# Graph layer and top-2 mixture of experts on one core: expert tiles with fewer than 128 new rows, run from the third step on, and own products made ahead

## The chip, the core and the metric

The kernel runs on one core of one Trainium2 chip. Its engines are PE (TensorE), DVE (VectorE), ACT (ScalarE), POOL (GpSimd) and SP (SyncE), which here only issues DMAs. The metric is the device time of one execution in microseconds; lower is better.

## The reference

`x` has 3,125 rows of 256. A graph layer gathers 50,000 edges, sorted by destination, and a mixture of eight experts takes the two best experts of each row. Everything is float32.

```python
xn = layernorm(x)
agg = segment_sum(edge_weight[:, None] * (xn @ w_nbr)[src], dst)
x1 = x + agg + xn @ w_own + bias
z = layernorm(x1)
top_p, top_idx = top_k(softmax(z @ Wr + br), 2)
w = top_p / top_p.sum()
xe = layernorm(z) * ln_g[e] + ln_b[e]
y[e] = gelu(xe @ W1[e] + b1[e]) @ W2[e] + b2[e]
out = x1 + sum of w * y[e] over the row's two experts
```

## The kernel before

The rows, with 32 rows of padding in front, make 25 row tiles of 128 (`NT`); the edges make 49 groups (`NG`) of eight chunks of 128 edges. Two groups belong to a row tile.

**Start.** SP loads the index tables and `x`. DVE and ACT normalise `x` and SP writes the result to the table `tab` in HBM, five parts through three buffers. Meanwhile POOL gathers the chunks of the first three groups from the raw `x`, since `tab` is not there yet; DVE takes their statistics (`raw_stats`, `raw_scales`), ACT scales them (L813), and then DVE makes their one-hot matrices `S` (`one_hot`, L553).

**Steps.** Step `i` of 24 (a 25th follows apart) does this, each engine in a written order:

- POOL issues the gathers of groups `2i` and `2i + 1` from `tab`, one indirect DMA a chunk (`gathers`, L306); between the halves of the first it writes the rows of tile `i - 2` to its experts' buckets (`to_buckets`, two indirect DMAs, L351), and it adds finished expert rows to the output (`add_rows`, an accumulating indirect DMA, L363). The gathers run three groups ahead of PE (`RING`).
- PE adds up each group by sixteen products with `S` (`group`, L949), makes the row tile's own and neighbour products (`own_transpose`, `products`, L970 and L973), and routes the tile before it: `z_transpose`, `logits` (L990), and `ranks` (L999, L1000), which counts the rows that each expert has so far.
- DVE adds groups to `agg`, forms x1 and z (`x1_and_z`), takes the two best experts (`route`, which ends with `so_far`), turns ranks to bucket rows (`places`, ends with `place_i`, L690) and chooses the next expert tiles (`next_tile`).
- ACT copies PE's transposes, scales, and applies gelu.

**Expert tiles.** `next_tile` takes the expert with the most waiting rows; a tile is always 128 rows of its bucket (`next_row` advances by 128). Nothing is chosen before step `LEAD` = 6, when so many rows wait that a full tile is certain. From step 6 on each step runs two tiles, and one tile is: SP loads 1.16 MB of first-layer weights (`weights`) and 128 bucket rows (`tokens`), PE transposes the rows (`rows_t`, L1009), ACT scales them, PE does the first layer (`layer1`, L1022), ACT gelu, PE the second layer (`layer2`, L1038), DVE adds the bias and weighs the rows (`rows_back`, L720 to L723), POOL adds them to the output. In PE's order of a step `logits` stands behind `layer2(a - 1)` and `ranks` behind `layer1(a)`.

**Tail.** Behind the loop come the last two row tiles' routing and the remaining tiles; up to tile 48 (`SURE` = 49) they are certain. Whether tiles 49 to 55 (`MT` = 56) are used is known only at run time: each engine reads `tile_used`. On PE this is a recursion, `tiles_from` (L1086 to L1098), whose untaken branches stand behind all the nested ones. On POOL it is a row of tests (L397). The rest of each expert's last tile is filled with pad rows, which POOL writes behind the last bucket write (L391).

## Time and profile before

| | us |
|---|---|
| median of 3 runs | 820.72 (819.41 to 825.72) |
| the profiled execution | 825.27 |
| its span, first to last instruction | 823.4 |
| PE busy | 675.9 (82%) |
| POOL busy | 519.0 (63%) |
| DVE busy | 440.4 (53%) |
| ACT busy | 239.2 (29%) |

All durations below are of the profiled execution. A matrix product of float32 appears as two matmul records, so a group's sixteen products are x32.

### The profile page before, as it was taken

What the parts mean: (1) busy time and instruction counts of PE and PEld (TensorE: products, weight loads), DVE (VectorE), ACT (ScalarE), POOL (GpSimd) and SP (SyncE); (2) the same over time, 40 slices, a digit from 0 to 9 for tenths busy, and PEclk for the clock granted to TensorE, in tenths of its full rate; (3) what the DMA queues carried; (4) which work ended last, traced back from release to release, by engine and by line L of the source; (5) the groups of instructions that cost most, each with busy time, mean ns of one, the idle gap of its engine ahead of it and who ended that gap; (6) DMA issues with size and microseconds to landing.
All of it is one profiled execution on the core that took longest, in us unless ns stands there. A gap on an engine that the chain in (4) does not pass through costs nothing. (4 is left out here: it accounts for less than half of the span.)

```text
span 823.4 us, 15248 instructions
## 1 busy us (share of the span) xinstructions
PE 675.9 (82%) x4670; PEld 636.2 (77%) x4670; DVE 440.4 (53%) x2294; ACT 239.2 (29%) x726; POOL 519.0 (63%) x529
## 2 busy tenths in 40 slices
PE   0056647678998999989999999989998987999982
PEld 0046646668998998889888998889888976999971
DVE  7556655656565655655666556674667365441100
ACT  4451111112332333223332233222322233434330
POOL 7526777777677777777777777777777724222220
PEclk9998877889999999999999999999999998999995
DMA  9805665377557665775577556774677446666630
GB/s 298 293 23 189 213 215 160 110 237 239 162 161 229 225 194 141 227 237 164 167 227 238 188 153 219 237 220 138 205 235 229 131 136 199 213 193 193 200 87 7
DMA packets 57011, 155.08 MB, mean 188 GB/s; under 512 B 10784, under 2 KB 34848, under 8 KB 49248
## 3 DMA queue, kind: packets, MB, share of 16 engines
q1 hardware_dynamic: 27840, 88.16, 31.0%
q0 software_dynamic: 29088, 65.89, 28.9%
q8 instruction: 43, 0.70, 0.3%
q14 instruction: 40, 0.33, 0.1%
HBM read 132.85 MB, written 21.16 MB: 187 GB/s over the span
## 5 line engine op out<-in xcount | busy, mean ns | idle before, releaser
L306 POOL DMA_INDIRECT G<-tab,idx x368 | 354.1, 962 | 132.9 <-issue 111.2
L949 PE MATMUL ps_agg<-S,G 128*128 128x128 f32 x1568 | 214.2, 299 | 86.7 <-DMA G<-tab,idx 43.8
L949 PEld LDWEIGHTS ps_agg<-S,G 128*128 128x128 f32 x1568 | 204.2, 212 | 91.4 <-DMA G<-tab,idx 48.0
L870 ACT ACTIVATE hid_t<-ps_h,wx 128x128 f32<-128x128 f32 x416 | 118.9, 368 | 319.9 <-PE ps_h L1022 319.9
L1038 PE MATMUL ps_o<-w_sb,hid_t 128*128 x832 | 195.3, 389 | 5.0 <-issue 5.0
L1022 PE MATMUL ps_h<-xe_t,wx 128*128 128x128 f32 x1664 | 195.8, 276 | 0.9 <-issue 0.9
L1022 PEld LDWEIGHTS ps_h<-xe_t,wx 128*128 128x128 f32 x1664 | 192.4, 192 | 2.8 <-issue 1.2
L1038 PEld LDWEIGHTS ps_o<-w_sb,hid_t 128*128 128x128 f32 x832 | 159.0, 196 | 27.1 <-issue 6.6
L363 POOL DMA_INDIRECT out<-y,y_idx x52 | 83.8, 1612 | 101.5 <-DMA out<-y,y_idx 44.4
L553 DVE TENSOR_SCALAR S<-iota_f,rel,wgt_sb 128x128 f32<-128x128 f32 x392 | 129.0, 363 | 1.4 <-issue 1.4
L720 DVE TENSOR_TENSOR y<-ps_o,wx 128x256 f32<-128x256 f32 x52 | 22.1, 425 | 176.0 <-PE ps_o L1038 147.4
L351 POOL DMA_INDIRECT buckets<-zrow,place_i x50 | 49.6, 992 | 46.5 <-DVE place_i L690 29.1
L858 ACT ACTIVATE xe_t<-ps_t,wx 128x128 f32<-128x128 f32 x104 | 42.5, 469 | 120.1 <-PE ps_t L1009 120.1
L571 DVE TENSOR_TENSOR agg<-agg,ps_agg 128x128 f32<-128x128 f32 x48 | 13.8, 287 | 59.6 <-PE ps_agg L949 58.9
L594 DVE TENSOR_SCALAR root<-root,vs 128x1 f32<-128x1 f32 x150 | 40.9, 273 | 3.0
L834 ACT ACTIVATE z_t<-ps_z 128x256 f32<-128x256 f32 x25 | 9.6, 383 | 81.1 <-PE ps_z L981 81.1
L841 ACT ACTIVATE zrow<-z,nmr,root 128x256 f32<-128x256 f32 x50 | 27.3, 600 | 10.3 <-DVE nmr L631 10.3
L970 PE MATMUL ps_x<-wown_sb,own_t 128*128 128x256 f32 x100 | 26.2, 384 | 4.5 <-issue 3.8
L306 POOL DMA_INDIRECT G<-x,idx x24 | 23.5, 980 | 7.2 <-issue 7.2
L598 DVE SCALAR_TENSOR_TENSOR root<-root 128x1 f32<-128x1 f32 x150 | 24.2, 161 | 5.2
L610 DVE TENSOR_TENSOR xs<-xs,ps_x 128x256 f32<-128x256 f32 x25 | 10.5, 422 | 30.5 <-PE ps_x L973 30.5
L999 PE MATMUL ps_x<-so_far,ones 128*128 128x16 f32 x50 | 9.0, 257 | 20.3 <-DVE so_far L663 20.3
(119 smaller groups left out, 551.6 us busy)
## 6 DMA issues: line engine op xcount, KB each, us to landing
wx<-W1x SPq DMA_DIRECT2D x52, 1158.0 KB
w_sb<-W SPq DMA_DIRECT2D x8, 1024.0 KB, 6.9
xe<-buckets SPq DMA_DIRECT2D x52, 129.0 KB, 4.9
G<-tab,idx POOLq DMA_INDIRECT x368
xs<-x SPq DMA_DIRECT2D x5, 640.0 KB, 9.1
tab<-wx SPq DMA_DIRECT2D x5, 640.0 KB, 7.7
out<-xs SPq DMA_DIRECT2D x25, 128.0 KB
buckets<-pad POOLq DMA_DIRECT2D x8, 129.0 KB, 2.5
```

The source lines that it names most:

```text
L306: pool.indirect_dma_start(out=to, out_offset=None, in_=rows, in_offset=bass.IndirectOffsetOnAxis(ap=at, axis=0)).then_inc(done, 16)
L351: pool.indirect_dma_start(out=buckets, out_offset=bass.IndirectOffsetOnAxis(ap=place_i[:, 2 * b + k:2 * b + k + 1], axis=0), in_=zrow[:, ( ...
L363: pool.indirect_dma_start(out=out, out_offset=bass.IndirectOffsetOnAxis(ap=y_idx[:, k:k + 1], axis=0), in_=y[:, k * D:(k + 1) * D], in_off ...
L553: last = dve.tensor_scalar(S[:, s * P:(s + 1) * P], iota_f[:, :], rel[:, c:c + 1], wgt_sb[:, c:c + 1], ALU.is_equal, ALU.mult)
L594: n = step(dve.tensor_scalar(r[:, 4:5], r[:, j + 1:j + 2], r[:, j + 1:j + 2], v[:, j + 1:j + 2], ALU.mult, ALU.mult))
L841: last = act.activation(zrow_v[:, t % 2, k, 0:D], z[:, :], ACT.Identity, bias=nmr[:, :], scale=root[:, 8 + 5:8 + 6])
L858: last = act.activation(xe_t[:, (k * KD + d) * P:(k * KD + d + 1) * P], ps_t[:, 0, d * P:(d + 1) * P], ACT.Identity, bias=wx[:, w * WX + A ...
L870: act.activation(hid_t[:, (k * KH + j) * P:(k * KH + j + 1) * P], ps_h[:, j // 4, j % 4 * P:(j % 4 + 1) * P], ACT.Gelu, bias=wx[:, w * WX ...
L949: last = pe.matmul(ps_agg[:, g % 2, d * P:(d + 1) * P], G[:, s * D + d * P:s * D + (d + 1) * P], S[:, s * P:(s + 1) * P], start=(k == 0 an ...
L970: pe.matmul(ps_x[:, 0, 0:D], own_t[:, d * P:(d + 1) * P], wown_sb[:, d * D:(d + 1) * D], start=(d == 0), stop=False)
L1022: last = pe.matmul(ps_h[:, j // 4, j % 4 * P:(j % 4 + 1) * P], wx[:, at:at + P], xe_t[:, (k * KD + d) * P:(k * KD + d + 1) * P], start=(d ...
L1038: last = pe.matmul(ps_o[:, 0, 0:D], hid_t[:, (k * KH + j) * P:(k * KH + j + 1) * P], w2_sb[:, ds(e * (KH * D) + j * D, D)], start=(j == 0) ...
```

## The change

`next_tile` now takes as many rows as wait, up to 128: `fresh` is that number, `next_row` advances by it, and the tile is read from 128 rows that end at the last new one. The rows in front of the new ones are old rows or, at the start of a bucket, pad rows; `is_new` is 0 for them, so `rows_back` adds nothing for them. Buckets therefore begin 128 rows later, and the pad rows in front of them are written by SP at the start and no longer by POOL at the end. `LEAD` is 3, so tiles run from step 3 on, and `MT` grows to 63.

For row tiles 3 to 14 (`AHEAD`) the own product `x @ w_own` is made in steps 0 to 2, four a step: ACT writes the normalised rows, PE transposes them into `ps_t` (`ahead_transpose`), ACT copies, PE multiplies into `ps_o` (`ahead_product`), and DVE adds bias and product to `xs` (`ahead_add`). `own_transpose`, `own_copy` and the own half of `products` then do nothing for these tiles.

The staging of `tab` has five buffers, so its waits for earlier writes go. DVE's one-hots of the first three groups stand between the raw statistics. All second-layer weights are loaded by step 2. In PE's steps the groups are cut in two halves, `logits` and `ranks` stand earlier, and PE's tail tests each tile by itself.

```diff
-    NXG = 3
...
-    LEAD = 6
+    LEAD = 3
     EARLY = 2 * (NT + 1 - LEAD)
     FIRST = EARLY - 4
     SURE = -(-2 * N // P)
-    MT = (2 * N + E * (P - 1)) // P
+    LEFT = E * (P - 1)
+    MT = EARLY + (LEFT + 2 * P + LEFT) // P
...
+    AHEAD = range(LEAD, 5 * LEAD)
...
-        return min((a + LEAD + 2) // 2, NT - 1)
+        return min(a // 2 + LEAD - 2, NT - 1)
...
+            for e in range(E):
+                sp.dma_start(buckets[e * BUCKET:e * BUCKET + P, :], pad[:, :]).then_inc(pads_out, 16)
...
+                for e in range(3 * i + 1, min(3 * i + 4, E)):
+                    out_weights(e)
...
+            dve.wait_ge(wgt_in, 16)
             for g in range(RING):
                 if g:
                     dve.wait_ge(raw_stat, g)
                 raw_stats(g)
+                for k in range(CG):
+                    if k == 2:
+                        raw_scales(g)
+                    one_hot(g, k)
             dve.wait_ge(small_in, 5 * 16)
...
+            def ahead_add(t):
+                n = t - AHEAD[0]
+                at = xs[:, t * D:(t + 1) * D]
+                dve.wait_ge(ahead_ready, n + 1)
+                m = step(dve.tensor_tensor(at, at, bias_sb[:, :], ALU.add))
+                dve.wait_ge(ahead_done, n + 1)
+                after(m)
+                dve.tensor_tensor(at, at, ps_o[:, 0, 0:D], ALU.add).then_inc(ahead_added, 1)
...
+                n = step(dve.tensor_tensor(key[:, :], waiting[:, :], next_row[:, :], ALU.subtract))
+                after(n)
+                n = step(dve.tensor_reduce(most[:, :], key[:, :], AX.X, ALU.max))
+                after(n)
+                m = step(dve.tensor_scalar(fresh_i[:, :], most[:, :], float(P), None, ALU.min))
+                n = step(dve.tensor_scalar(hot[:, :], key[:, :], most[:, :], None, ALU.is_equal))
+                m = step(dve.tensor_copy(fresh[:, :], fresh_i[:, :]))
+                after(n)
+                n = step(dve.tensor_tensor(at_e[:, :], hot[:, :], next_row[:, :], ALU.mult))
+                m = step(dve.scalar_tensor_tensor(out=next_row[:, :], in0=hot[:, :], scalar=fresh[:, :],
+                                                  in1=next_row[:, :], op0=ALU.mult, op1=ALU.add))
+                after(n)
+                n = step(dve.tensor_reduce(at_f[:, :], at_e[:, :], AX.X, ALU.add))
+                dve.tensor_scalar(is_new[:, a:a + 1], pid[:, :], fresh[:, :], float(P), ALU.add, ALU.is_ge)
+                after(n)
+                n = step(dve.tensor_scalar(tile_row[0:1, a:a + 1], at_f[0:1, :], fresh[0:1, :], float(-P),
+                                           ALU.add, ALU.add))
+                after(n)
+                after(m)
...
+                dve.tensor_scalar(at, at, back[:, D + 1:D + 2], is_new[:, a:a + 1], ALU.mult, ALU.mult).then_inc(m_y, 1)
...
+                for b in range(EARLY + 4 + 3 * (a - FIRST - 1), min(EARLY + 7 + 3 * (a - FIRST - 1), MT)):
...
+            def ahead_copy(t):
+                n = t - AHEAD[0]
+                act.wait_ge(ahead_tr, n + 1)
+                if n:
+                    act.wait_ge(ahead_done, n)
+                act.activation(ahead_t, ps_t[:, 0, 0:KD * P], ACT.Copy).then_inc(ahead_copied, 1)
+                if t + 2 in AHEAD:
+                    ahead_own_rows(t + 2)
...
+            def ahead_transpose(t):
+                n = t - AHEAD[0]
+                pe.wait_ge(ahead_ready, n + 1)
+                if n:
+                    pe.wait_ge(ahead_copied, n)
+                for d in range(KD):
+                    last = pe.transpose(ps_t[:, 0, d * P:(d + 1) * P],
+                                        ahead_rows[:, n % 2 * D + d * P:n % 2 * D + (d + 1) * P], ident[:, :])
+                last.then_inc(ahead_tr, 1)
+            def ahead_product(t):
+                n = t - AHEAD[0]
+                pe.wait_ge(ahead_copied, n + 1)
+                if n:
+                    pe.wait_ge(ahead_added, n)
+                for d in range(KD):
+                    last = pe.matmul(ps_o[:, 0, 0:D], ahead_t[:, d * P:(d + 1) * P], wown_sb[:, d * D:(d + 1) * D],
+                                     start=(d == 0), stop=(d == KD - 1))
+                last.then_inc(ahead_done, 1)
...
+                ahead = ahead_of(i)
+                for t in ahead[0:1]:
+                    ahead_transpose(t)
+                group(2 * i, range(CG // 2))
+                for t in ahead[0:1]:
+                    ahead_product(t)
+                if i >= 1:
+                    z_transpose(i - 1)
+                group(2 * i, range(CG // 2, CG))
+                if i >= 1:
+                    logits(i - 1)
+                for t in ahead[1:2]:
+                    ahead_transpose(t)
+                    ahead_product(t)
                 if a is not None:
                     rows_t(a)
-                if i >= 1:
-                    z_transpose(i - 1)
                 if a:
                     layer2(a - 1)
                 if i >= 1:
-                    logits(i - 1)
+                    ranks(i - 1)
+                for t in ahead[2:3]:
+                    ahead_transpose(t)
                 if a is not None:
                     layer1(a)
+                own_transpose(i)
+                if a is not None:
                     rows_t(b)
-                own_transpose(i)
-                if i >= 1:
-                    ranks(i - 1)
-                group(2 * i + 1)
+                group(2 * i + 1, range(CG // 2))
+                for t in ahead[2:3]:
+                    ahead_product(t)
+                for t in ahead[3:4]:
+                    ahead_transpose(t)
+                group(2 * i + 1, range(CG // 2, CG))
                 if a is not None:
                     layer2(a)
                 products(i, i)
-                if a is not None:
+                if b is not None:
                     layer1(b)
+                for t in ahead[3:4]:
+                    ahead_product(t)
             z_transpose(NT - 2)
+            logits(NT - 2)
             own_transpose(NT - 1)
-            group(NG - 1)
-            products(NT - 1, NT - 2)
+            group(NG - 1, range(CG // 2))
+            ranks(NT - 2)
+            group(NG - 1, range(CG // 2, CG))
+            rows_t(FIRST)
+            products(NT - 1, NT - 1)
             layer2(FIRST - 1)
-            pe.wait_ge(x1_ready, NT)
-            logits(NT - 2)
-            rows_t(FIRST)
             layer1(FIRST)
-            ranks(NT - 2)
             z_transpose(NT - 1)
-            layer2(FIRST)
             logits(NT - 1)
             rows_t(FIRST + 1)
+            layer2(FIRST)
             ranks(NT - 1)
             layer1(FIRST + 1)
...
-            def tiles_from(a):
-                if a == MT:
-                    layer2(a - 1)
-                    return
+            def used(a):
                 pe.wait_ge(tile_ready, a + 1)
-                with pe.If(pe.value_load(tile_used[0:1, a:a + 1], min_val=0, max_val=1)):
-                    rows_t(a)
-                    layer2(a - 1)
+                return pe.value_load(tile_used[0:1, a:a + 1], min_val=0, max_val=1)
+            with pe.If(used(SURE)):
+                rows_t(SURE)
+            layer2(SURE - 1)
+            for a in range(SURE, MT):
+                with pe.If(used(a)):
                     layer1(a)
-                    tiles_from(a + 1)
-                with pe.Else():
-                    layer2(a - 1)
-            tiles_from(SURE)
+                    if a + 1 < MT:
+                        with pe.If(used(a + 1)):
+                            rows_t(a + 1)
+                    layer2(a)
```

On DVE and ACT the calls stand in the matching order: in steps 0 to 2 the four `ahead_add` come behind `add_group(2i)`, behind `route`, behind `places` and at the step's end; behind the loop `route` and `places` of tile 23 come before the last group. On POOL `to_buckets(NT - 2)` comes two `add_rows` earlier.

PE in steps 0 and 1, before: groups (`ps_agg`), own rows and own products (`ps_z`, first `ps_x`), neighbour products, then tile 0's routing up to its ranks (`so_far`).

```order
L949 MATMUL ps_agg<-S,G 128x128 x16
L959 MATMUL ps_z<-ident,xn_t 128x128 x2
L949 MATMUL ps_agg<-S,G 128x128 x16
L970 MATMUL ps_x<-wown_sb,own_t 128x256 x2
L973 MATMUL ps_x<-wnbr_sb,agg 128x256 x2
L949 MATMUL ps_agg<-S,G 128x128 x16
L981 MATMUL ps_z<-ident,z 128x128 x2
L990 MATMUL ps_x<-wr_sb,z_t 128x8 x2
L959 MATMUL ps_z<-ident,xn_t 128x128 x2
L999 MATMUL ps_x<-so_far,ones 128x16
```

The same engine and place now, from the first row of step 0 to the second group; `ps_t` and `ps_o` from `hid_t` are the ahead transposes and products.

```order
L1019 MATMUL ps_t<-ident,hid_t 128x128 x2
L1007 MATMUL ps_agg<-S,G 128x128 x8
L1029 MATMUL ps_o<-wown_sb,hid_t 128x256 x2
L1007 MATMUL ps_agg<-S,G 128x128 x8
L1019 MATMUL ps_t<-ident,hid_t 128x128 x2
L1029 MATMUL ps_o<-wown_sb,hid_t 128x256 x2
L1019 MATMUL ps_t<-ident,hid_t 128x128 x2
L1041 MATMUL ps_z<-ident,xn_t 128x128 x2
L1007 MATMUL ps_agg<-S,G 128x128 x8
L1029 MATMUL ps_o<-wown_sb,hid_t 128x256 x2
L1019 MATMUL ps_t<-ident,hid_t 128x128 x2
L1007 MATMUL ps_agg<-S,G 128x128 x8
```

A transpose of ahead rows now stands in front of the first group, and two products and three pairs of transposes lie between the first group and the end of the second.

POOL from the middle of step 3 to step 5, before: gathers (`G`) and bucket writes.

```order
L306 DMA G<-tab,idx 128x256 x16
L351 DMA buckets<-zrow,place_i 33024x258 x2
L306 DMA G<-tab,idx 128x256 x16
L351 DMA buckets<-zrow,place_i 33024x258 x2
L306 DMA G<-tab,idx 128x256 x16
```

The same place now; `out` is the accumulating write of expert rows.

```order
L319 DMA G<-tab,idx 128x256 x16
L363 DMA buckets<-zrow,place_i 33024x258 x2
L319 DMA G<-tab,idx 128x256 x12
L375 DMA out<-y,y_idx 3328x256
L319 DMA G<-tab,idx 128x256 x4
L363 DMA buckets<-zrow,place_i 33024x258 x2
L319 DMA G<-tab,idx 128x256 x4
L375 DMA out<-y,y_idx 3328x256
```

The accumulating writes begin three steps earlier, at the end of step 4 instead of 7.

PE at the tiles that may be unused, before: first layer, the test of the next tile, its transposes, second layer (which begins with `tile_e`).

```order
L1022 MATMUL ps_h<-xe_t,wx 128x128 x16
L1091 TENSOR_LOAD tile_used
L1091 ISA x2
L1091 COMPARE_AND_BRANCH
L1009 MATMUL ps_t<-ident,xe 128x128 x2
L1031 TENSOR_LOAD tile_e
```

The same place now.

```order
L1197 TENSOR_LOAD tile_used
L1197 ISA x2
L1203 COMPARE_AND_BRANCH
L1111 MATMUL ps_h<-xe_t,wx 128x128 x16
L1197 TENSOR_LOAD tile_used
L1197 ISA x2
L1206 COMPARE_AND_BRANCH
L1098 MATMUL ps_t<-ident,xe 128x128 x2
L1206 UNCONDITIONAL_BRANCH
```

There are two tests a tile now, and the second layer follows the transposes in either case, so the branch of the last used tile passes over two transposes alone; before, it went to a second layer behind all nested bodies.

## Rows read from the trace of the kernel before

**Rows 1.** The page: the span and its number of instructions.

```profile
span 823.4 us, 15248 instructions
```

**Rows 2.** Stretches: length; PE, PEld, DVE, ACT, POOL busy; PEclk, DMA share, GB/s.

```profile
197.00:658.00 461.00, 432.42 (x3101) 410.89 (x3100) 270.44 (x1410) 138.07 (x439) 348.17 (x339) 0.97 0.64 198
658.00:701.00 43.00, 34.21 (x222) 30.57 (x221) 25.18 (x145) 12.57 (x39) 14.43 (x17) 0.92 0.53 170
701.00:798.00 97.00, 97.00 (x678) 91.63 (x677) 24.34 (x145) 39.95 (x134) 22.40 (x15) 1.00 0.63 185
```

**Rows 3.** Groups by line: `x`count, busy us, mean ns, idle us before; POOL.

```profile
L306 POOL DMA_INDIRECT G<-tab,idx x368 | 354.1, 962 | 132.9 <-issue 111.2 <-PE ps_agg L949 21.4 <-ACT zrow L841 0.3
...
L363 POOL DMA_INDIRECT out<-y,y_idx x52 | 83.8, 1612 | 101.5 <-DMA out<-y,y_idx 44.4 <-DVE y L723 29.2 <-issue 22.6
L351 POOL DMA_INDIRECT buckets<-zrow,place_i x50 | 49.6, 992 | 46.5 <-DVE place_i L690 29.1 <-issue 11.9 <-DMA buckets<-zrow,place_i 5.5
```

**Rows 4.** Chain that ended last, 640 to 660 us: start, length, what.

```profile
645.38 3.67 PE ps_h L1022 x32
...
649.83 3.67 PE ps_agg L949 x32
653.51 3.46 PE ps_o L1038 x16
656.96 0.86 PE ps_x L970 x4
```

**Rows 5.** Waits of POOL, 62 to 660 us: us, times, longest.

```profile
POOL buckets L351 <- DVE place_i L690: 17.0, 9, 4.5
```

**Rows 6.** POOL in order of time: start, us, instruction, idle before it.

```profile
56.14 0.95 POOL L306 DMA_INDIRECT G<-tab,idx  x1 [21.09 <-PE ps_agg L949]
...
75.54 0.99 POOL L351 DMA_INDIRECT buckets<-zrow,place_i  x1 [4.54 <-DVE place_i L690]
...
652.60 1.00 POOL L351 DMA_INDIRECT buckets<-zrow,place_i  x1 [1.99 <-DVE place_i L690]
```

**Rows 7.** ACT in order of time, 46 to 53 us.

```profile
46.84 4.04 ACT L813 ACTIVATE G<-G,nmr_r,rstd_r 128x256 f32<-128x256 f32 x8 [0.47 <-DVE nmr_r L488]
...
52.30 0.59 ACT L821 ACTIVATE xn_t<-xs,nmr_x,rstd 128x256 f32<-128x256 f32 x1
```

**Rows 8.** PE in order of time, 50 to 74 us.

```profile
50.51 5.36 PE L949 MATMUL ps_agg<-S,G 128*128 128x128 f32 x32 [42.88 <-DVE S L553]
...
73.14 0.61 PE L999 MATMUL ps_x<-so_far,ones 128*128 128x16 f32 x2 [5.21 <-DVE so_far L663]
```

**Rows 9.** Groups by line, as rows 3: an add of DVE.

```profile
L604 DVE TENSOR_TENSOR xs<-xs,bias_sb 128x256 f32<-128x256 f32 x25 | 10.4, 417 | 0.0
```

**Rows 10.** PE in order of time between loop and tail.

```profile
693.95 0.69 PE L1009 MATMUL ps_t<-ident,xe 128*128 128x128 f32 x2 [4.10 <-DMA xe<-buckets]
694.97 5.63 PE L1038 MATMUL ps_o<-w_sb,hid_t 128*128 x16 [0.33 <-issue]
```

**Rows 11.** PE in order of time at the end.

```profile
787.38 3.73 PE L1022 MATMUL ps_h<-xe_t,wx 128*128 128x128 f32 x32
...
794.62 3.73 PE L1022 MATMUL ps_h<-xe_t,wx 128*128 128x128 f32 x32
801.20 1.17 PE L1038 MATMUL ps_o<-w_sb,hid_t 128*128 x2 [2.85 <-issue]
804.08 5.26 PE L1038 MATMUL ps_o<-w_sb,hid_t 128*128 x14 [1.71 <-issue]
```

**Rows 12.** PE's branch in `tiles_from`: count, ns min/median/max, first and last start.

```profile
L1091 PEldq COMPARE_BRANCH  x4: 72/78/3355, 775.1 to 796.9; - x4
```

**Rows 13.** POOL's accumulating writes near the end, in order of time.

```profile
793.55 1.55 POOL L363 DMA_INDIRECT out<-y,y_idx  x1 [3.74 <-issue]
798.84 1.55 POOL L363 DMA_INDIRECT out<-y,y_idx  x1 [3.74 <-issue]
```

**Rows 14.** POOL's test of a used tile, L397.

```profile
L397 POOLq TENSOR_LOAD <-tile_used x7: 285/290/296, 792.1 to 816.5; - x7
```

More of the change, by code:

```diff
@@ L436, in _ @@
             step(dve.tensor_scalar(dst_row, dst_sb[:, :], float(FRONT), None, ALU.add))
[L438 to L439 removed]
+            for to, part in ((next_row, 0.0625), (bucket_key, 0.125)):
+                step(dve.scalar_tensor_tensor(out=to[:, :], in0=iota_e[:, 0:E], scalar=part, in1=bucket_at[:, :],
+                                              op0=ALU.mult, op1=ALU.add))
             step(dve.tensor_scalar(outside[:, 0:1], pid[:, :], float(FRONT), None, ALU.is_ge))
@@ L874, in _ @@
             own_rows(0)
+            for t in AHEAD[0:2]:
+                ahead_own_rows(t)
             for i in range(NT - 1):
                 a, b = tiles_of(i)
+                ahead = ahead_of(i)
+                for t in ahead[0:1]:
+                    ahead_copy(t)
+                if i >= 1:
+                    z_copy(i - 1)
                 if a is not None:
@@ L879, in _ @@
                 if i >= 1:
-                    z_copy(i - 1)
                     zn_of(i - 1)
-                if a is not None:
-                    gelu(a)
-                    scaled(b)
-                own_copy(i)
-                own_rows(i + 1)
+                for t in ahead[1:2]:
+                    ahead_copy(t)
                 if i >= 1:
@@ L889, in _ @@
                 if a is not None:
+                    gelu(a)
+                own_copy(i)
+                own_rows(i + 1)
+                for t in ahead[2:4]:
+                    ahead_copy(t)
+                if a is not None:
+                    scaled(b)
                     gelu(b)
@@ L933, in _, with group @@
                 pe.wait_ge(r_again, 16 * SLOTS)
+                pe.wait_ge(r_s, NT * NG + 1)
                 pe.sem_inc(carried, 1)
-            def group(g):
-                for k in range(CG):
+            def group(g, part=range(CG)):
+                for k in part:
                     c = g * CG + k
```

223 lines of the change are left out of this document (114 added, 109 removed).

## The prediction

> **What bounds the kernel now.** I read the span first: 823.4 us between the first and the last instruction [rows 1], 1.9 us less than the profiled execution's 825.27 us. The profiled execution lies 4.5 us above the median of 820.72 us, so I make the sum against 825.27 and carry the difference, not the level, to the median.
>
> The busy times by stretch come next [rows 2]. From 701 to 798 us PE is busy in every microsecond: this is the tail, where only expert tiles run. From 197 to 658 us, the steps with two expert tiles each, PE is busy 432 of 461 us, so something else holds it about 6% of the time. From 658 to 701 us, between the loop and the tail, PE stands still 8.8 of 43 us.
>
> What holds the loop is POOL, which writes the descriptors of every gather. A gather takes it 0.96 us and 0.30 us of issue, a write of bucket rows 0.99 + 0.30, an accumulating write of expert rows 1.61 + 0.30 [rows 3]. A step with tiles has 16, 2 and 2 of them: 20.2 + 2.6 + 3.8 = 26.6 us. A step without tiles has no accumulating writes: 22.8 us. PE's share of a step with tiles is 24.8 us at full clock: two groups at 3.67, two first layers at 3.67, two second layers at 3.46, 1.7 for the two pairs of products, and seven transposes, logits and ranks. Four of these fit between the first layer's end (649.05) and the group's start (649.83), 0.8 us; I take 1.6 for all, an estimate [rows 4]. So POOL leads by 1.8 us a step, and what POOL waits for is added to the time. Between 62 and 660 us that is one thing: the bucket places that DVE computes, 17.0 us in nine waits [rows 5]. One of 4.5 us comes before the first bucket write, one of 2.0 us at 652.60, between the halves of the last group of gathers [rows 6]; the other seven, 10.5 us, lie in the steps with tiles.
>
> **The change part by part.** I follow POOL to the start of the last group of gathers, and PE from there.
>
> *Start, +0.7 us.* DVE's one-hots move ahead of the last raw statistics, which frees ACT: its last scaling began at 46.84 because it came behind two others held by DVE [rows 7], and I put it 4 us earlier. But PE's first instruction in step 0 is now a transpose of ahead rows, and ACT writes those behind the last scaling (4.0 us), a table load and `own_rows(0)`. With two more activations of 0.6 us that is about 49.5 to 50.5 us, where PE's first group began at 50.51 [rows 8]. The first gather from `tab` at 56.14, after a wait of 21.1 us for that group [rows 6], stays where it is. Four of the eight 1 MB second-layer weights and the pad rows are now queued on SP right behind the `tab` writes, while the last raw gathers land. Bounds -5 and +4.
>
> *Steps 0 to 2, +5.8 us.* The twelve ahead products cost PE transposes and 0.86 us of products each, ACT one copy (0.6 at most, as for the same tile in rows 7), DVE two adds of 0.42 [rows 4, 9]. In front of the second group lie two products and three pairs of transposes, 3.7 us with their hand-offs; x1 of tile 0 comes 2.3 us later, and three ahead additions (0.84 us each) and a wait of about 1 us for one of them lie between it and the first place. PE stood still 5.2 us there, waiting for the routing [rows 8], but this is the very chain that POOL waits on, so nothing hides it: the first bucket write slips by 5.8 us. At the second I find about 2 us of slack. If everything were hidden: 0; if each of the twelve showed a whole turn: under the rivals.
>
> *Three more steps with tiles, +11.5 us.* Tiles run from step 3 instead of 6, so six more accumulating writes, 1.91 us each [rows 3], lie in POOL's loop. POOL has no gap there to put them in.
>
> *Place waits in the loop, -7.5 us.* The logits now come before `layer2(a - 1)` and the ranks before `layer1(a)`; before, 3.46 us of second layer and 3.67 us of first layer stood ahead of them [rows 4]. Places come some 3.5 us earlier against a mean wait of 10.5 / 7 = 1.5 us, and in steps 3 to 14 PE loses 0.86 + 0.22 us of own work. Of the 10.5 us I leave 3. The own work itself saves no time, because PE isn't the bound. Bounds -10.5 and 0. The last group of gathers thus starts 0.7 + 5.8 + 11.5 - 7.5 = 10.5 us later.
>
> *Tail, -21.7 us.* The reference's routing on its inputs gives the experts 754, 592, 1143, 550, 1517, 477, 429 and 788 rows. Rounded up to 128 that is 52 tiles, as the trace has (x52) [rows 3]. With the new rule (the expert with most waiting rows, up to 128 of them), taken over the 25 row tiles, 55 tiles come out; the first four hold 99, 94, 94 and 84 rows. The loop takes 42 instead of 36, so 13 instead of 16 are left. First layers of two successive tiles start at 787.38 and 794.62 [rows 11], so a tile is 7.24 us of PE; three fewer save 21.7.
>
> *Between loop and tail, -7.8 us.* PE stood still 8.8 us [rows 2], 4.1 us of it for the last bucket rows, and then ran a second layer in 5.63 instead of 3.46 us [rows 4, 10]; the granted clock was 0.92 on the mean there [rows 2]. That is 11.0 us. Now the last two tiles are routed before the first tail tiles run, which gives PE two first and two second layers to do meanwhile, and the eight pad writes leave POOL. I leave 3.2 us. Bounds -11.0 and 0.
>
> *Last tile, -6.4 us.* Behind the last first layer, PE branched to code far away: 3.36 us for that one branch [rows 12]; the second layer began 2.85 us late, stopped again for 1.71 us, and ended at 809.34, 11.0 us after the first layer (798.35), where a tile's transposes and second layer take 7.24 - 3.57 = 3.7 [rows 11]. Now only two transposes are jumped over. Against that, the last accumulating writes wait for each other and come 5.3 us apart [rows 13], so the last one would be about 0.9 us late. Bounds -7.3 and 0.
>
> *End, +2.9 us.* MT grows from 56 to 63, so behind the last used tile POOL tests eight flags instead of four. A test is a load of 0.29 us and three shorter instructions, about 0.72 us with their gaps (an estimate) [rows 14].
>
> Next-tile arithmetic grows by three small DVE operations a tile; DVE is busy 270 of 461 us in the loop [rows 2], which hides it. The pad rows move to SP at the start; they are needed by the first tile, 40 us behind them, and no gather from `tab` runs before 56.14 [rows 6].
>
> Sum: 10.5 - 21.7 - 7.8 - 6.4 + 2.9 = -22.5 us; 825.27 - 22.5 = 802.8 us for a profiled execution, and 820.72 - 22.5 = 798 us for the median.
>
> **A rule against the change.** On PE one branch took 3.36 us and the median of the four is 0.08 us [rows 12]; the long one was the only one that jumped. After the last used tile the new kernel jumps over eight bodies (first layer, transposes, second layer), after which all engines must still meet. The Trainium skill, Runtime: NRT & Kernel Launch, section Instruction fetch mechanics, says that a taken branch to a page that isn't loaded yet stalls until the page has been fetched; the long branch agrees with it. By that section's 256 instructions a page, eight bodies of some 125 instructions are four pages: an estimate of four stalls, 13 us, and +2 us at the end instead of 0.
>
> **Rivals.**
> *A, the ahead chain (slower).* Each of the twelve ahead products is a turn PE, ACT, PE, DVE, PE in engines that work in order. At PE's slow clock (first group 5.36 instead of 3.67 us [rows 4, 8], up to twice as long) a turn is 0.8 + 0.6 + 1.7 + 0.8 = 3.9 us. If none is covered, twelve cost 47 us where I count 6, and the time is 839 us. For it: POOL already waits in step 2. Against it: half groups of gathered rows lie between most transposes and products. It decides once POOL's waits for places in steps 2 to 4 pass 10 + 22.5 = 33 us.
> *B, PE ends last.* If each of the eight jumps costs 3.36 us and a test like POOL's 0.72, PE needs 33 us behind the last second layer. From the last second layer to the end of the span POOL's write, its landing, the tests and a drain take 823.4 - 809.3 = 14.1 us, and 17 with four more tests. +16: 814 us. Against it: other engines' jumps are short ones, and so may these be.
> *C, the loop keeps its waits.* PE is 1.8 us below POOL, and a fall of its clock costs more than that. All 10.5 us stay and the first steps lose 3 more: 798 + 7.5 + 3 = 808 us.
> *D, more tiles than 55.* Each costs 7.24 us: 805 us for one. The counts are exact, so this is unlikely.
>
> **Chances.** Forecast 0.58 (784 to 806), C 0.20, B 0.10, A 0.09 (821 to 839), D 0.03. The lower end takes the favourable bounds of the start, the waits and the junction (-4, -3, -3, and 4 less in the first steps); the upper holds C and B. 1%, about what a measurement tells from no change, is 8.2 us. Faster by more (below 812.5): forecast, C and D, 0.81. Within: B and the mild part of A, 0.12. Slower: the full A, 0.07.
>
> **What would show it.** Right: 55 tiles, 13 of them behind the last row tile; the bucket write of 652.60 coming 3 to 13 us later; the wait before the first bucket write near 10 us; PE still under 5 us between loop and tail; the last second layer under 5 us. Wrong: place waits over 33 us in the first steps (A), PE's drain ending after POOL's (B), loop steps of 27.2 us (C), other counts (D).

## The result, and the profile after

| | before | after |
|---|---|---|
| median of 4 runs, us | 821.62 (819.41 to 825.72) | 799.64 (798.74 to 799.92) |
| ratio after / before, 95% interval | | 0.9725 (0.9685 to 0.9765) |
| the profiled execution, us | 825.27 | 799.65 |
| its span, us | 823.4 | 797.7 |

The change makes the kernel 2.8% faster: 22.0 us between the medians, 25.6 us between the profiled executions (that of before lay near the slowest of its four). The forecast was 798 us from a sum of -22.5 us.

The three stretches that answer to [rows 2]: the steps with tiles, the junction between loop and tail, the tail with the end (columns as there).

```profile
138.00:658.00 520.00, 487.02 (x3563) 463.60 (x3562) 325.23 (x1773) 155.09 (x491) 401.43 (x389) 0.98 0.66 204
658.00:700.00 42.00, 39.10 (x270) 36.03 (x269) 28.15 (x168) 14.93 (x47) 20.00 (x18) 1.00 0.62 190
700.00:797.00 97.00, 80.20 (x552) 75.23 (x550) 28.51 (x197) 32.23 (x108) 18.74 (x12) 0.93 0.49 142
```

PE now stands still 2.9 us in the junction, where it was 8.8 us. The third row isn't full because the end lies in it.

POOL's groups, against [rows 3]:

```profile
L319 POOL DMA_INDIRECT G<-tab,idx x368 | 353.8, 961 | 136.4 <-issue 110.9 <-PE ps_agg L1007 24.5 <-ACT zrow L886 0.6
L375 POOL DMA_INDIRECT out<-y,y_idx x55 | 89.0, 1617 | 82.7 <-DVE y L752 67.0 <-issue 11.6 <-DMA out<-y,y_idx 4.1
L363 POOL DMA_INDIRECT buckets<-zrow,place_i x50 | 49.6, 992 | 36.6 <-DVE place_i L713 22.3 <-issue 14.3
```

55 accumulating writes stand for 55 tiles, as counted. One of each kind of DMA costs what it cost before (961, 1617 and 992 ns), so the prices of the sum held, and only numbers and waits changed. All of POOL's waits between 150 and 658 us, in the steps with tiles (us, times, longest), against [rows 5]:

```profile
POOL G L319 <- issue: 92.0, 302, 0.3
POOL buckets L363 <- issue: 11.6, 38, 0.3
POOL out L375 <- issue: 10.3, 34, 0.3
POOL out L375 <- DVE y L752: 1.2, 4, 0.3
POOL G L319 <- ACT zrow L886: 0.6, 2, 0.3
```

No row says `<- DVE place_i` any more. Every wait left is 0.3 us, the ordinary gap between two of POOL's DMAs, so the loop is POOL's queue alone. Four points of POOL in order of time, against [rows 6]:

```profile
59.54 0.95 POOL L319 DMA_INDIRECT G<-tab,idx  x1 [24.52 <-PE ps_agg L1007]
...
84.72 0.99 POOL L363 DMA_INDIRECT buckets<-zrow,place_i  x1 [10.38 <-DVE place_i L713]
...
658.19 0.99 POOL L319 DMA_INDIRECT G<-tab,idx  x1 [0.31 <-issue]
...
663.25 1.00 POOL L363 DMA_INDIRECT buckets<-zrow,place_i  x1 [0.30 <-issue]
```

The first gather comes 3.4 us later than before and the first bucket write 9.2 us. The last group of gathers begins at 658.19 us. Before, it began here:

```profile
645.86 0.99 POOL L306 DMA_INDIRECT G<-tab,idx  x1 [0.30 <-issue]
```

That is 12.3 us later. The bucket write between its halves moved by only 10.65 us (652.60 to 663.25), because before it had a wait of 1.99 us in front, which is gone. What comes ahead of the first gather: the last raw statistics on DVE, first before and then after,

```profile
39.73 1.40 DVE L478 BATCH_NORM_STATS2 stat_r<-G 128x6 f32<-128x256 f32 x4 [4.22 <-DMA G<-x,idx]
```

```profile
42.26 1.40 DVE L485 BATCH_NORM_STATS2 stat_r<-G 128x6 f32<-128x256 f32 x4 [6.98 <-DMA G<-x,idx]
```

then ACT and PE after, against [rows 7, 8]:

```profile
45.18 4.04 ACT L837 ACTIVATE G<-G,nmr_r,rstd_r 128x256 f32<-128x256 f32 x8 [0.50 <-DVE nmr_r L495]
...
51.13 1.08 ACT L846 ACTIVATE hid_t<-xs,nmr_x,rstd 128x256 f32<-128x256 f32 x2
```

```profile
51.77 0.69 PE L1019 MATMUL ps_t<-ident,hid_t 128*128 128x128 f32 x2 [44.14 <-ACT hid_t L846]
52.25 3.62 PE L1007 MATMUL ps_agg<-S,G 128*128 128x128 f32 x16
55.66 1.82 PE L1029 MATMUL ps_o<-wown_sb,hid_t 128*128 128x256 f32 x4
57.32 1.95 PE L1007 MATMUL ps_agg<-S,G 128*128 128x128 f32 x16
```

PE waits 44.1 us for the ahead rows in `hid_t`; only then does its first group run, cut in two by an ahead product of 1.82 us.

At the other end, the chain that ended last, as in [rows 4], up to the last group of the loop on PE: the last gather that PE waits for and the half group that uses it, first before and then after.

```profile
630.62 6.85 DMA G<-tab,idx
...
637.51 3.63 PE ps_agg L949 x16
```

```profile
643.00 4.79 DMA G<-tab,idx
...
647.84 2.05 PE ps_agg L1007 x16
...
658.42 3.57 PE ps_agg L1007 x32
```

The stretches of these two half groups, before and after (columns as in [rows 2]; the granted clock is the third number from the end):

```profile
637.50:641.10 3.60, 3.59 (x18) 3.59 (x19) 0.13 (x2) 0.00 (x0) 2.83 (x3) 0.53 0.53 167
```

```profile
647.80:649.90 2.10, 2.06 (x19) 2.06 (x19) 0.46 (x3) 0.00 (x0) 1.59 (x2) 1.00 0.48 135
```

The last two tiles on PE, against [rows 11]:

```profile
765.77 3.73 PE L1111 MATMUL ps_h<-xe_t,wx 128*128 128x128 f32 x32
...
773.01 3.73 PE L1111 MATMUL ps_h<-xe_t,wx 128*128 128x128 f32 x32
776.59 3.62 PE L1128 MATMUL ps_o<-w_sb,hid_t 128*128 x16
```

The end of the chain that ended last, and the branches and tests of the tail, against [rows 12 to 14] (count, ns min/median/max, first and last start):

```profile
780.24 0.42 DVE y L749
...
781.39 1.56 POOL out L375
```

```profile
L1203 PEldq COMPARE_BRANCH  x14: 71/208/1791, 735.3 to 789.0; - x14
```

```profile
L405 POOLq TENSOR_LOAD <-tile_used x14: 283/288/308, 744.1 to 790.9; - x14
```

The last second layer follows its first layer at once. The last of POOL's 14 tests begins at 790.9 us, 9.5 us behind the start of the last write; the eight tests of unused tiles are what the end now holds.

### The profile page after: what moved, and what is told of

The parts are those of the page before. It is cut to its first block and busy times, and to the rows that moved or that the text cites. A ratio compares the mean times of both kernels' runs of the same rounds, so it can differ in the third digit from the quotient of the medians.

```text
span 797.7 us, 16073 instructions
## 1 busy us (share of the span) xinstructions
PE 676.3 (85%) x4820; PEld 638.7 (80%) x4820; DVE 470.6 (59%) x2564; ACT 251.2 (31%) x756; POOL 519.4 (65%) x524
## 5 line engine op out<-in xcount | busy, mean ns | idle before, releaser
L1007 PE MATMUL ps_agg<-S,G 128*128 128x128 f32 x1568 | 201.6, 287 | 37.1 <-DMA G<-tab,idx 37.1
L917 ACT ACTIVATE hid_t<-ps_h,wx 128x128 f32<-128x128 f32 x440 | 125.5, 368 | 339.1 <-PE ps_h L1111 339.1
L1007 PEld LDWEIGHTS ps_agg<-S,G 128*128 128x128 f32 x1568 | 193.3, 202 | 41.6 <-DMA G<-tab,idx 41.4
L1111 PE MATMUL ps_h<-xe_t,wx 128*128 128x128 f32 x1760 | 208.6, 277 | 0.0
L1111 PEld LDWEIGHTS ps_h<-xe_t,wx 128*128 128x128 f32 x1760 | 204.8, 193 | 1.7
L1128 PEld LDWEIGHTS ps_o<-w_sb,hid_t 128*128 128x128 f32 x880 | 164.0, 191 | 20.6 <-issue 0.4
L375 POOL DMA_INDIRECT out<-y,y_idx x55 | 89.0, 1617 | 82.7 <-DVE y L752 67.0
L363 POOL DMA_INDIRECT buckets<-zrow,place_i x50 | 49.6, 992 | 36.6 <-DVE place_i L713 22.3
L1019 PE MATMUL ps_t<-ident,hid_t 128*128 128x128 f32 x24 | 5.0, 293 | 44.1 <-ACT hid_t L846 44.1
L1057 PE MATMUL ps_x<-wnbr_sb,agg 128*128 128x256 f32 x100 | 25.8, 380 | 0.2 <-DVE agg L585 0.2
L752 DVE TENSOR_SCALAR y<-y,xe,is_new 128x256 f32<-128x256 f32 x55 | 24.1, 437 | 0.0
## 6 DMA issues: line engine op xcount, KB each, us to landing
w_sb<-W SPq DMA_DIRECT2D x8, 1024.0 KB, 10.7
```

The source lines that it names most:

```text
L363: pool.indirect_dma_start(out=buckets, out_offset=bass.IndirectOffsetOnAxis(ap=place_i[:, 2 * b + k:2 * b + k + 1], axis=0), in_=zrow[:, ( ...
L375: pool.indirect_dma_start(out=out, out_offset=bass.IndirectOffsetOnAxis(ap=y_idx[:, k:k + 1], axis=0), in_=y[:, k * D:(k + 1) * D], in_off ...
L917: act.activation(hid_t[:, (k * KH + j) * P:(k * KH + j + 1) * P], ps_h[:, j // 4, j % 4 * P:(j % 4 + 1) * P], ACT.Gelu, bias=wx[:, w * WX ...
L1007: last = pe.matmul(ps_agg[:, g % 2, d * P:(d + 1) * P], G[:, s * D + d * P:s * D + (d + 1) * P], S[:, s * P:(s + 1) * P], start=(k == 0 an ...
L1057: last = pe.matmul(ps_x[:, 0, 0:D], agg_v[:, t % 3, d, :], wnbr_sb[:, d * D:(d + 1) * D], start=(t in AHEAD and d == 0), stop=(d == KD - 1))
L1111: last = pe.matmul(ps_h[:, j // 4, j % 4 * P:(j % 4 + 1) * P], wx[:, at:at + P], xe_t[:, (k * KD + d) * P:(k * KD + d + 1) * P], start=(d ...
```

## The experiments

All times are medians; "after" is 799.64 us. Each run was compared with the kernel before on its own chip: after the medians, the ratio to it with its 95% interval. The changed kernel has a ratio of 0.9725; it was not run again beside them, and the median of the kernel before was 822.57, 822.92 and 828.13 us there (821.62 above). So a difference of 1 or 2 us from 799.64 says nothing by itself.

| run | edit | us | ratio to before |
|---|---|---|---|
| e1_lead6 | tiles from step 6 | 808.16 | 0.982 (0.976 to 0.987) |
| e11_lead5 | tiles from step 5 | 799.07 | 0.967 (0.959 to 0.975) |
| e2_no_ahead | no products ahead | 789.03 | 0.958 (0.953 to 0.963) |
| e3_nested_tail | PE's old tail | 805.73 | 0.980 (0.974 to 0.985) |
| e4_old_order | old order in the steps with tiles | 813.19 | 0.990 (0.984 to 0.996) |
| e7_later_loads | W2 and pad rows behind the raw gathers | 793.63 | 0.961 (0.955 to 0.967) |
| e6_pool_tail | nested tests on POOL | 793.38 | 0.962 (0.956 to 0.968) |
| e5_first_group | e2 and two moves at the start | 779.91 | 0.945 (0.939 to 0.951) |
| e8_both | e5 and e6 | 775.33 | 0.940 (0.934 to 0.946) |
| e9_all_three | e8 and e7 | 769.42 | 0.932 (0.923 to 0.940) |
| e10_second_write | e9 and the second bucket write later | 767.16 | 0.929 (0.921 to 0.936) |

### What earlier tiles are worth: e1_lead6, e11_lead5

```diff
-    LEAD = 3
-    AHEAD = range(LEAD, 5 * LEAD)
+    LEAD = 6        # 5 in e11
+    AHEAD = range(3, 15)
```

(`ahead_of` keeps its first three steps.)

> Tiles run from step 6 on again, the rest of the changed kernel kept (own products of row tiles 3 to 14 still in steps 0 to 2, new orders, new tail). The routing of this data then fills 52 tiles instead of 55, and 16 instead of 13 stand behind the loop. Theory (each earlier tile is bought with POOL time in the loop and paid back behind it): three more tiles of 7.24 us behind the loop, +21.7, and six fewer accumulating writes of 1.92 us (three steps of 22.9 instead of 26.65 us), -11.5: +10.2, about 810 us. Rival (the early tiles themselves are worth all of the gain): back to 820 or more. Rival (they are worth nothing, the gain is in junction, last tile and waits): 800 or less.

> The changed kernel with tiles from step 5 instead of step 3 (own products ahead kept). This data then fills 52 tiles instead of 55, 14 instead of 13 behind the loop. Theory (a tile behind the loop costs 7.24 us, an accumulating write in the loop 1.92 us): one tile more behind, +7.2, four writes fewer in the loop, -7.7, seven tests of 0.73 us instead of eight: -1 us, 797 to 800 us, so that the third step buys nothing that the fifth does not. Rival (every step earlier counts): halfway to e1_lead6, about 804 us.

Both run 52 tiles:

```profile
L375 POOL DMA_INDIRECT out<-y,y_idx x52 | 83.7, 1610 | 97.9 <-DVE y L752 81.1 <-issue 16.8
```

e1 is 8.5 us slower than after where 10.2 were expected; e11 is 0.6 us faster where 1 was expected, which is no measured difference. The trade holds within 2 us: a tile behind the loop is 7.24 us, a write in the loop 1.92. By it, steps 3 and 4 buy nothing on this data, since the partly filled early tiles make three tiles more; all the worth lies in step 5. Both rivals of e1 (820 or more, 800 or less) and that of e11 (804) are out.

### The products made ahead: e2_no_ahead

```diff
-    AHEAD = range(LEAD, 5 * LEAD)
+    AHEAD = range(0)
```

(The three waits for the whole of AHEAD go with it.)

> Only the products made ahead are gone; row tiles 3 to 14 make their own products in their own step, as row tiles 15 to 24 do in both kernels. Theory (they only cost at the start, and the loop has room for them, since steps 15 to 23 run at 26.65 us with own products): group 0 no longer stands behind a transpose that waits for ScalarE until 51.77 us, so the first gather of tab leaves 15 to 21 us earlier, the first bucket write comes at 70 to 73 instead of 84.7 us, the loop keeps its 26.65 us, and the whole is 12 to 15 us shorter: about 786 us. Rival (the products made ahead are what took the waits for places out of the loop): start earlier, but POOL waits for place_i in the loop again, up to 10 us, 795 to 800 us or more.

10.6 us faster than after. PE and POOL at the start:

```profile
30.73 6.48 PE L1004 MATMUL ps_agg<-S,G 128*128 128x128 f32 x32 [23.11 <-ACT G L836]
50.73 0.69 PE L1038 MATMUL ps_z<-ident,xn_t 128*128 128x128 f32 x2 [13.53 <-ACT xn_t L863]
```

```profile
37.48 0.95 POOL L318 DMA_INDIRECT G<-tab,idx  x1 [2.48 <-PE ps_agg L1004]
...
72.22 1.00 POOL L362 DMA_INDIRECT buckets<-zrow,place_i  x1 [9.60 <-DVE place_i L712]
```

The first group runs from 30.73 instead of 52.25 us, the first gather comes 22 us earlier, the first bucket write 12.5 us. POOL waits for places three times in the whole kernel (22.0 us, after has 22.3), never between 150 and 650 us. So the products made ahead took no wait out of the loop; they cost 10.6 us and gave nothing here. The gain is a little under the 12 to 15 us expected. The first bucket write came where the theory had it, at 72.22 us, but at the bucket write of 663.25 us only 10.7 of the 12.5 us were left (652.54 us here). POOL had no wait in between; its gathers took 966 ns each instead of 962, and why is not shown. At the start the second group still stood behind `own_transpose(0)` (13.53 us wait for `xn_t` in front of 50.73), which e5 takes up.

### PE's tail: e3_nested_tail

```diff
-            with pe.If(used(SURE)):
-                rows_t(SURE)
...
+                with pe.If(...):
+                    rows_t(a)
+                    layer2(a - 1)
+                    layer1(a)
+                    tiles_from(a + 1)
+                with pe.Else():
+                    layer2(a - 1)
```

> TensorE's tail is written as before (each tile's body inside the one before it, the last layer 2 in an Else behind all of them); everything else as in the changed kernel. Theory (the slow last tile was the far jump into the Else: layer 2 of the last tile took 11.0 us there and takes 3.5 us now): +7.5, the last layer 2 starting some 6 us late behind a branch of over 3 us, about 807 us. Rival (it was the place of the last tile among the gathers, or the clock): no change, 799 to 801 us.

6.1 us slower than after in the median, 4.2 us in the profiled execution. The last tile, and its two branches:

```profile
772.11 3.73 PE L1111 MATMUL ps_h<-xe_t,wx 128*128 128x128 f32 x32
779.12 5.40 PE L1128 MATMUL ps_o<-w_sb,hid_t 128*128 x16 [3.28 <-issue]
```

```profile
L1200 PEldq COMPARE_BRANCH  x7: 72/72/3867, 730.9 to 774.3; - x7
```

```profile
L1205 PEldq COMPARE_BRANCH  x1: 3598/3598/3598, 781.7 to 781.7; - x1
```

The branch into the Else took 3.87 us, the second layer behind it 5.40 instead of 3.62 us (the granted clock was 0.68 there, 1.00 in the first layer ahead of it), and the jump out of the Else another 3.60 us, which nobody waited for. From the end of the first layer to that of the second 8.7 us passed, where after has 3.5. The rival (no change) is out, though the lower clock is a part of the price: the layer starts 3.28 us late and runs 1.8 us longer.

### The order within a step: e4_old_order

```diff
-                group(2 * i, range(CG // 2))
-                z_transpose(i - 1)
-                group(2 * i, range(CG // 2, CG))
-                logits(i - 1); rows_t(a); layer2(a - 1); ranks(i - 1); layer1(a); own_transpose(i); rows_t(b)
+                group(2 * i)
+                rows_t(a); z_transpose(i - 1); layer2(a - 1); logits(i - 1)
+                layer1(a); rows_t(b); own_transpose(i); ranks(i - 1)
```

(PE's order in steps 3 to 23; ACT and DVE to match.)

> In the steps with expert tiles (3 to 23) TensorE, ScalarE and VectorE take their pieces in the order of the kernel before (groups whole, transposes of z behind the first group, route behind the first rows_back, ranks just ahead of the second group); steps 0 to 2, own products ahead, tile plan and tail as in the changed kernel. Theory (the new order made the places ready earlier in the step): POOL waits for place_i in the loop come back, some 9 us in all in the 21 steps, about 809 us. Rival (the waits went because row tiles 3 to 14 lost their own products, or because tiles run from step 3): no waits in the loop, 799 to 801 us.

13.6 us slower in the median, from 806.89 to 817.44 us; the profiled execution is the lowest of the four. Between 150 and 658 us it has

```profile
POOL buckets L363 <- DVE place_i L713: 9.5, 7, 2.4
```

where after has no such row. So the order did remove the waits, not the products ahead (which e4 keeps, and without which e2 has no waits either). Which of its moves did it was not tried. Without the 0.3 us of issue that each of the seven holds, these waits are 7.4 us, and the profiled execution is 7.2 us longer than that of after. What the three slower ones add isn't in a trace; their granted clocks were lower (0.955 to 0.961, against 0.974).

### The start: e7_later_loads

```diff
+            sp.wait_ge(gathered[NQ - 1], 16 * Q)
             out_weights(0)
```

> The changed kernel, but SyncE waits for the last raw gather before it issues the loads of W2 and the writes of padding, which otherwise run from 33 us on beside the last raw gathers. Theory (the start is +3.4 instead of +0.7 us later because those transfers starved the raw gathers, 42 to 49 GB/s on their queue from 33 to 42 us): VectorE's last raw statistics start at 39.5 instead of 42.3 us, the first gather of tab at 57 instead of 59.5 us, and all behind it moves: -2.5 us, about 797 us. Rival (the gathers are late by GpSimd's issue alone): no change at the start. Rival (the loads then collide with the gathers of tab or come late for the first tile): -2.5 at the start, given back by step 4.

6.0 us faster, more than twice the 2.5 expected:

```profile
36.84 1.41 DVE L486 BATCH_NORM_STATS2 stat_r<-G 128x6 f32<-128x256 f32 x4 [1.67 <-DMA G<-x,idx]
```

```profile
53.84 0.95 POOL L320 DMA_INDIRECT G<-tab,idx  x1 [18.89 <-PE ps_agg L1008]
...
79.03 1.00 POOL L364 DMA_INDIRECT buckets<-zrow,place_i  x1 [10.41 <-DVE place_i L714]
```

The last raw statistics come 5.4 us earlier than after, and 2.9 us earlier than in the kernel before, where one expert's W2 was loaded beside the gathers. The first gather and the first bucket write come 5.7 us earlier than after, and all of it reaches the end: the first rival (no change at the start) is out, and the collision later that the second foresaw didn't show. So the loads of 1 MB and the pad rows held the raw gathers: with them the DMA engines were 93% busy from 33 to 42 us, without them 34% from 33 to 37 us. The size is less sure than the cause, since the other runs that keep these transfers have their last raw statistics at 40.28 to 42.45 us. The Trainium skill, DMA: Bandwidth & Descriptors, section Queues, rings and completion order, says that a DMA engine takes turns between the queues and changes only after a whole packet of descriptors. The run shows that the gathers were held, by 5.4 us, but not the turns.

### The end: e6_pool_tail

```diff
+            def rest(a):
...
+                with pool.If(...):
+                    add_rows(a)
+                    rest(a + 1)
+                with pool.Else():
+                    pool.wait_ge(m_sum, 16 * a)
```

> The changed kernel, but GpSimd's tests of the last tiles stand inside one another (a tile's body holds the test of the next; the wait for the last write stands in the Else), so one test fails instead of eight, and it is made while the last write is under way. Theory (the end of 17.5 us holds eight tests of 0.73 us in a row behind the last write): -5 us, about 794.5 us. Rival (the jump over the bodies into the Else costs what TensorE's did in the kernel before, 3.4 us, behind the write): -2 us or less.

6.3 us faster. The last write and the span:

```profile
777.77 1.56 POOL L375 DMA_INDIRECT out<-y,y_idx  x1 [5.47 <-DVE y L759]
```

```profile
span 788.0 us, 16040 instructions
```

From the start of the last write to the end of the span 10.2 us pass, after has 16.3. The 6.1 us are the eight tests; the one that fails is made while the write is on its way. None of POOL's branches took more than 0.05 us, so the rival (a jump of 3.4 us) is out. This profiled execution (the fastest of its four, 790.01 us) also had its first gather 3.2 us earlier than after without an edit there: the raw gathers' landing varies.

### Putting it together: e5_first_group, e8_both, e9_all_three, e10_second_write

```diff
             for g in range(RING):
+                if g == RING - 1:
+                    own_rows(0)            # ACT: ahead of the third raw group
...
-                if i >= 2:
+                if i >= 3:                 # POOL: 4 in e10
                     to_buckets(i - 2)
...
                     gathers(2 * i + 1)
+                if i == 2:
+                    to_buckets(0)
```

(POOL now writes tile 0's rows behind the gathers of groups 4 and 5. e10 also has tile 1's behind the whole of group 6.)

> As e2_no_ahead (no products ahead), and two moves in the start: ScalarE scales the rows of row tile 0 before the third raw group instead of behind it, and GpSimd issues the gathers of groups 4 and 5 ahead of the first bucket write instead of behind half of group 4. Theory (from the first gather of tab on the kernel is GpSimd's queue, and what counts is when it starts and what it waits for before the loop): e2 had its first gathers at 37.5 us but stood 11.6 us for group 1 and some 9.6 us for the first places; group 1 is now done at about 43 instead of 57 us, GpSimd issues without a gap from 37.5 to about 70 us, the second bucket write comes near 79 instead of 95 us, and the loop of 26.65 us a step follows: 13 to 17 us below e2, about 774 us. Rival (TensorE or VectorE becomes the bound once GpSimd runs ahead): waits for place_i in every step, 780 to 789 us.

> e5_first_group with the tail of e6_pool_tail. Theory: the two stretches do not touch, so the gains add, about 769 us; rivals as in those two.

> e8_both with the later loads of e7_later_loads. Theory: the third raw group is scaled some 5 us earlier, which is what group 2 and VectorE's sums for row tile 0 wait for there too; the first places come at 65 instead of 70 us and GpSimd's wait for the second places (8.9 us at 78 to 87 us in e8) is shorter or comes earlier: -5 us, about 770 us. Rival (the second places wait for a chain of its own, row tile 1's, that does not begin with the third raw group): -2 us or less.

> e9_all_three, and the second bucket write also issued behind the whole of its step's first group of gathers (group 6) instead of in its middle. Theory (GpSimd stands for the second places with four gathers of group 6 behind it, 5 us of issue that fit into the wait): another -4 to -5 us, about 765 us. Rival (TensorE's and VectorE's chain of a row tile, some 15 us, is what the next groups wait for, so that GpSimd only waits later, for group_done): no change against e9.

e5 is 9.1 us faster than e2, not 13 to 17. POOL issues from 37.8 us with one gap of 3 us where none was expected, and the second places were late:

```profile
86.90 0.99 POOL L362 DMA_INDIRECT buckets<-zrow,place_i  x1 [8.77 <-DVE place_i L715]
```

```profile
65.28 0.61 PE L1085 MATMUL ps_x<-so_far,ones 128*128 128x16 f32 x2 [4.49 <-DVE so_far L688]
...
84.70 0.61 PE L1085 MATMUL ps_x<-so_far,ones 128*128 128x16 f32 x2 [4.13 <-DVE so_far L688]
```

The ranks of row tiles 0 and 1 (65.28 and 84.70 us) are 19.4 us apart, which is the time of one row tile through PE and DVE; the expectation of e10 still takes it as some 15. In it a whole group took 5.86 us where 3.67 is its time at full clock; the granted clock of that stretch (66.6 to 72.4 us) was 0.62. Neither the theory's 774 nor the rival's waits in every step: one wait, 8.8 us. e8 is 4.6 us below e5 and e9 5.9 us below e8, close to the sums (-5 and -5). e10 gives 2.3 us more where 4 to 5 were expected, and the runs of the two overlap (767.04 to 772.58 and 766.71 to 768.05 us), so this last step is not clear of noise:

```profile
81.50 0.99 POOL L363 DMA_INDIRECT buckets<-zrow,place_i  x1 [1.98 <-DVE place_i L725]
...
101.03 0.99 POOL L363 DMA_INDIRECT buckets<-zrow,place_i  x1 [2.06 <-DVE place_i L725]
...
127.44 0.99 POOL L363 DMA_INDIRECT buckets<-zrow,place_i  x1 [1.81 <-DVE place_i L725]
```

The wait for the second places is 2.0 us now, but two more follow. Between 60 and 640 us POOL waits 5.8 us for places in three waits, where e9 has 6.1 us in two (4.90 and 1.24). Most of the wait was only moved, much as the rival had it. That fits a time of a row tile through PE and DVE that POOL's order doesn't change; no run shortened that time. e10 is 7.1% faster than the kernel before, and its interval (0.921 to 0.936) lies below that of the changed kernel (0.9685 to 0.9765): it is the version that beats both.

## Why the prediction came out

The total came out (798 us; 799.64 measured), and so did the large terms of the tail. That the total is so close is partly luck. Three steps of the sum missed: the start was mis-sized, the waits were counted with an issue time that stays, and PE came nearer to POOL, which no term had. And the sum was made for the profiled executions, which lie 25.6 us apart. The medians lie 22.0 us apart, mainly because the profiled execution of before was 3.7 us above its median; which terms hold these 3.7 us no trace shows.

- *Start, +0.7: mis-sized, +3.4.* The bound of +4 held. ACT's last scaling moved from 46.84 [rows 7] to 45.18 us, not by 4 us, because the loads and pad rows on SP, which I had named but covered by the bound alone, held the raw gathers (in e7, without them, the first gather comes 5.7 us earlier). PE's first group so began at 52.25 instead of 50.51 us [rows 8], 1.7 us of the 3.4. The other 1.7 us are the group itself: I left the first gather "where it is", though an ahead product of 1.82 us now cuts the group in two.
- *Steps 0 to 2, +5.8: measured 9.2 - 3.4 = 5.8.* The wait before the first bucket write is 10.38 us, "near 10" as said. The two parts were 3.0 us up to x1 of tile 0 (DVE adds the products to `xs` at 68.83 instead of 62.41 us, of which 3.4 belong to the start) and 2.8 us behind it, where 2.3 and 3.5 were forecast. e2 shows that this term and the transposes at the start are a price without a return.
- *Three more steps with tiles, +11.5, and place waits, -7.5: together +4.0, measured 12.3 - 9.2 = +3.1.* A wait in the list holds the 0.30 us of issue that POOL needs before any DMA. So the seven waits of 10.5 us had only 10.5 - 2.1 = 8.4 us to give, and the bound of -10.5 could not be reached. All 8.4 us went, where I left 3 of 10.5: two errors that nearly cancel, and 11.5 - 8.4 = 3.1. e4 shows that the new order did it.
- *PE's own distance: a term that the sum hadn't.* I followed POOL to the start of the last group of gathers and PE from there, as if both moved alike. POOL came there 12.3 us later, not 10.5. PE's last loop group began at 649.83 before [rows 4] and at 658.42 after, 8.6 us later. The lines of that chain show where the 3.7 us between them lie. The last gather that PE waited for landed in 4.79 instead of 6.85 us, and the half group behind it ran in 2.05 instead of 3.63 us: its stretch had a granted clock of 1.00 (the level of 2.4 GHz), where before it was 0.53 (about that of 1.2 GHz). Why the gather landed sooner was not tried.
- *Tail, -21.7, and junction, -7.8: -29.5 together.* From PE's last loop group to the end of the last first layer it was 148.5 us (649.83 to 794.62 + 3.73 [rows 4, 11]) and is 118.3 us (658.42 to 773.01 + 3.73): -30.2. The tile still takes 7.24 us (765.77 to 773.01), and PE lost 2.9 us in the junction where I had left it 3.2. e1 tests the tiles; the junction is read from the two traces alone, as no run took its edits back.
- *Last tile, -6.4: -7.5.* From the end of the first layer to that of the second 11.0 us before, 3.5 now. The 0.9 us that I took off for writes that wait for each other didn't come: the last write waited for DVE alone. e3, with 8.7 us, puts 5.2 us of the 7.5 on the nested tail; what the other 2.3 us were is open.
- *End, +2.9: +3.4.* From the last second layer's end to the end of the span it was 14.1 us and is 17.5 (780.24 to 797.7); e6 shows where it lies.
- *The sum of what was measured:* 8.6 - 30.2 - 7.5 + 3.4 = -25.7 us, against -22.5 forecast and 25.6 us between the profiled executions.
- *The rule against the change, and rival B.* The 14 branches of L1203 took 0.07 to 1.79 us, and PE was through its tests at 789.0 us, before POOL's last one. The Trainium skill, Runtime: NRT & Kernel Launch, section Instruction fetch mechanics, says that a branch to a page that isn't loaded stalls; e3's two jumps of 3.87 and 3.60 us agree with it. My estimate from that section, four stalls and 13 us for eight skipped bodies, was too high: no branch of this tail was longer than 1.79 us.
- *Rival A* did not come: POOL's waits for places in the first steps were one of 10.38 us, 4.54 of which were there before [rows 6], not 33 or more. *C* fell with the last place wait, *D* with the count of 55.

So the sum of a change like this can be right while a part of it works against the rest: without the products ahead the same change is worth 33.5 us (e2, 789.03 against 822.57 on its chip).

## What to carry to other kernels

Once one engine's issue queue is the bound, ask three things of it: when it starts, what it waits for before the loop, and what stands in it behind the last real work; here that was worth another 32 us, where the work that the change took from PE inside the loop was worth none. Moving work into an idle stretch is free only if nothing that the bound waits for stands behind it on an in-order engine. A sum over engines needs the distance between them as a term of its own. A wait that is to be removed counts without the issue time that stays.

## What the runs showed that I had not expected

- Loads of 1 MB and pad rows, issued while the last raw gathers were under way, held those back by 5.4 us (42.26 against 36.84 us), and by a different amount from run to run (40.28 us in e6, same transfers).
- Jumps over eight unused bodies in a row cost PE at most 1.79 us each, a jump over one nested body that holds the rest 3.87 us.
- PE's first half group took 3.62 us and the next half 1.95 us for the same 16 products, after PE had stood still for 44 us, and yet the granted clock of that stretch is recorded as 1.00, the level of 2.4 GHz (the third number from the end):

```profile
52.20:55.60 3.40, 3.40 (x18) 3.40 (x17) 0.00 (x0) 0.88 (x3) 0.00 (x0) 1.00 0.79 335
```
